# Output projection of two batches, tile by tile, inside an attention loop

### What is the reference?

```python
x = x + layernorm(attention(layernorm(x)))      # x: 4 x 1024 x 256, 16 heads of 16
x = x + layernorm(ffn(layernorm(x)))            # ffn chooses one of 9 paths for each row

def attention(x):
    xd = (x @ W_down).reshape(b, t, h, s)
    ...                                         # keys, queries, values of each head
    out = softmax(queries @ keys) @ values      # per head, 1024 x 1024
    return out.reshape(b, t, e) @ W_unify + b_unify

def ffn(x):
    x_mixed = mix(x)                            # each row with its two neighbours
    idx = argmax(tanh(x_mixed @ Wo1 + bo1) @ Wo2 + bo2)
    ...                                         # the chosen path's two matmuls
    return layernorm(x + collapsed)
```

### What was edited?

Sixteen of the 32 tiles (128 rows each) of the output projection, those of batches 0 and 1, move into attention: one or two where one group's accumulators have been read and the next group's products have not begun, in groups 4 to 13. They are made in banks 6 and 7 themselves, VectorE adds the bias and hands the bank back. The layer norms, residuals and features of these batches follow on VectorE and GpSimd between later groups; the features of batch 0 move from ScalarE to VectorE. `comb` holds more of the intermediate results, so the buffers of `projected` and `xfs` move. TensorE's and GpSimd's loops over the pairs are unrolled. Behind attention the order of the remaining projections and of batch 0's first steps is new.

```diff
+TILES_BEHIND = {4: 2, 5: 1, 6: 2, 7: 1, 8: 2, 9: 2, 10: 1, 11: 2, 12: 1, 13: 2}
+EARLY = 2
...
-        Y_BANK = [k % 8 for k in range(12)] + [4, 5, 2, 3]
+        Y_BANK = [0, 1, 2, 3, 4, 5, 2, 3]
...
 # VectorE
+            def early_tile(i, c):
+                b, t = divmod(i, TILES)
+                dve.wait_ge(y_done, i + 1)
+                dve.tensor_tensor(projected(b)[:, t, :], bank(6 + c)[:, 0:E], bu[:, 0, :], ALU.add).then_inc(y_read, 1)
...
+            def divide(q):
+                n, g = divmod(q, GROUPS)
+                sums(n, g, q == 0)
+                if q == min(TILES_BEHIND):
+                    dve.wait_ge(bu_loaded, 16)
+                for c in range(TILES_BEHIND.get(q, 0)):
+                    early_tile(TILE_BASE[q] + c, c)
+                if q == GROUPS * NPAIR - 1:
+                    dve.wait_ge(w_ffn, 16 * W_FFN_COUNT)
+                    attended(2, 0)
+                inverses(n, g)
+                quotients(n, g, n == 0)
+                if g == GROUPS - 1:
+                    turn_back(n)
+            for q in range(GROUPS * NPAIR):
+                divide(q)
+                if q == LAST_TILE[0]:
+                    attended_stats(0)
+                if q == LAST_TILE[0] + 1:
+                    first_residual(0)
+                    residual_stats(0, True)
+                if q == LAST_TILE[0] + 2:
+                    feature_shift(0)
+                if q == LAST_TILE[1]:
+                    attended_stats(1)
+                if q == LAST_TILE[1] + 1:
+                    first_features()
+                    first_residual(1)
+                    residual_stats(1)
+            attended(2, 1)
             mix(0)
-            for k in range(4):
-                attended(3, k)
-            first_residual(1)
-            residual_stats(1)
+            attended(2, 2)
+            attended(2, 3)
+            attended(3, 0)
+            attended(3, 1)
             route(0)
+            attended(3, 2)
+            attended(3, 3)
...
 # TensorE
                     pe.wait_ge(acc_read, CHUNKS * (GROUPS * n + g) - CHUNKS + c + 1)
+                    tiles = TILES_BEHIND.get(GROUPS * n + g - 1, 0)
+                    if tiles > c:
+                        pe.wait_ge(y_read, TILE_BASE[GROUPS * n + g - 1] + c + 1)
...
+            def early_tile(q, c):
+                i = TILE_BASE[q] + c
+                b, t = divmod(i, TILES)
+                pe.wait_ge(comb_ready, U * (b + 1))
+                pe.wait_ge(acc_read, CHUNKS * q + c + 1)
+                for u in range(U):
+                    ins = pe.matmul(bank(6 + c)[:, 0:E], comb[:, U * b + u, t * P:(t + 1) * P], wvu[:, u, :],
+                                    start=u == 0, stop=u == U - 1)
+                ins.then_inc(y_done, 1)
...
                     scores(n, JH * m, first)
                     scores(n, JH * m + 1, first)
+                    if m % KT == 1 and tiles > 1:
+                        early_tile(left, 1)
                     if behind:
                         products(*behind, 0, first)
                     scores(n, JH * m + 2, first)
                     scores(n, JH * m + 3, first)
                     if behind:
                         products(*behind, 1, first)
+                    if m % KT == 0 and tiles:
+                        early_tile(left, 0)
...
-            with pe.Fori(1, NPAIR) as n:
+            for n in range(1, NPAIR):
                 step(n, False)
...
-            for b in range(3):
-                for k in range(4):
-                    attended(b, k)
-            pe.wait_ge(consts, ALL_MADE + 5)
-            pe.wait_ge(y_read, 4 * 2)
+            attended(2, 0)
+            pe.wait_ge(acc_read, CHUNKS * GROUPS * NPAIR)
             for u in range(U):
                 turn(0, u)
-            for k in range(4):
-                attended(3, k)
+            for k in (1, 2, 3):
+                attended(2, k)
+            attended(3, 0)
             hidden(0)
+            attended(3, 1)
             route(0)
-            pe.wait_ge(y_read, 4 * 2 + 2)
+            attended(3, 2)
+            attended(3, 3)
+            pe.wait_ge(y_read, y_count(2, 1))
...
```

More of the change, by code:

```diff
@@ L43 @@
 HALVES, HT = 2, TILES // 2
+TILES_BEHIND = {4: 2, 5: 1, 6: 2, 7: 1, 8: 2, 9: 2, 10: 1, 11: 2, 12: 1, 13: 2}
+EARLY = 2
+TILE_BASE = {}
+for _q in range(B * U * 2):
+    TILE_BASE[_q] = sum(v for k, v in TILES_BEHIND.items() if k < _q)
+assert sum(TILES_BEHIND.values()) == EARLY * TILES
+LAST_TILE = [min(q for q in TILES_BEHIND if TILE_BASE[q] + TILES_BEHIND[q] >= TILES * (b + 1)) for b in range(EARLY)]
 FULL = PP - 1
@@ L161, in build @@
         rest = place[:, CHUNKS * words:CHUNKS * words + 2 * U * CHUNK].rearrange("p (k t) -> p k t", t=CHUNK)
-        ysb = part([P, TILES, E], start=0)
-        xfs = [part([P, TILES, E]) for _ in range(2)]
+        xfs = [comb[:, U:2 * U, :].rearrange("p u (t e) -> p (u t) e", e=E), part([P, TILES, E], start=0)]
         xfT = part([P, U, T + 2])
@@ L182, in projected, with y_count @@
         def projected(b):
-            if b == 0:
-                return ysb
-            return comb[:, U * (b - 1):U * b, :].rearrange("p u (t e) -> p (u t) e", e=E)
-        Y_BANK = [k % 8 for k in range(12)] + [4, 5, 2, 3]
+            at = (NPAIR - U, 0, 0, U * 2)[b]
+            return comb[:, at:at + U, :].rearrange("p u (t e) -> p (u t) e", e=E)
+        Y_BANK = [0, 1, 2, 3, 4, 5, 2, 3]
+        def y_count(b, k):
+            return EARLY * TILES + 4 * (b - EARLY) + k + 1
         consts = sem("consts")
@@ L237, in build @@
         comb_ready = sem("comb_ready")
+        bu_loaded = sem("bu_loaded")
         y_done = sem("y_done")
@@ L273, in build @@
         W_ATTN = 2 + 3 * U
-        W_FFN_COUNT = 2 + U + 2 + 3 + 2 + 2 + 2 + 2
+        W_FFN_COUNT = 2 + U + 2 + 2 + 2 + 2 + 2 + 2
         LEVELS = 3
@@ L371, in vectors @@
             def vectors():
-                sp.dma_start(bu[:, 0, :], across(b_unify, P)).then_inc(w_ffn, 16)
+                sp.dma_start(bu[:, 0, :], across(b_unify, P)).then_inc(bu_loaded, 16)
                 sp.dma_start(gam[:, 0, :], across(gamma, P)).then_inc(w_ffn, 16)
@@ L506, in _ @@
             more_constants()
-            with pool.Fori(1, NPAIR) as n:
-                for g in range(GROUPS):
-                    values(n, g, False)
+            every = slice(0, TILES)
+            for q in range(GROUPS * NPAIR):
+                if q < GROUPS * (NPAIR - 1):
+                    values(q // GROUPS + 1, q % GROUPS, False)
+                for b in range(EARLY):
+                    if q == LAST_TILE[b]:
+                        inverse_root(ln_y, b, every)
+                    if q == LAST_TILE[b] + 1:
+                        inverse_root(ln_r, b, every)
             pool.wait_ge(pv_done, GROUPS * KT * NPAIR)
@@ L517, in _ @@
             const(pool.memset(path[0:DM, :], 1.0))
-            every = slice(0, TILES)
             def residual(b, h):
@@ L570, in sequence @@
                     residual(b, 0)
-            for b in range(2):
-                inverse_root(ln_y, b, every)
-                inverse_root(ln_r, b, every)
             for b in range(B):
@@ L772, in _ @@
                 act.sem_inc(stored[h], 16)
-            for h in range(HALVES):
-                features(0, h)
             act.wait_ge(consts, ALL_MADE + 5)
@@ L975, in turn_back @@
                 dve.transpose(comb[:, bass.ds(n, 1), :].rearrange("p n t -> p (n t)"), num[:, :]).then_inc(comb_ready, 1)
[L977 to L982, removed]
             for c in range(CHUNKS):
                 dve.wait_ge(parts_stored[c], 16 * 2 * PARTS * B)
[L986 to L991, removed]
             def xt(b, t):
@@ L1003, in link @@
                 dve.wait_ge(dstep, steps[0] + steps[1])
+            def early_tile(i, c):
+                b, t = divmod(i, TILES)
+                dve.wait_ge(y_done, i + 1)
+                dve.tensor_tensor(projected(b)[:, t, :], bank(6 + c)[:, 0:E], bu[:, 0, :], ALU.add).then_inc(y_read, 1)
             def attended(b, k):
-                dve.wait_ge(y_done, 4 * b + k + 1)
+                dve.wait_ge(y_done, y_count(b, k))
                 dve.tensor_tensor(projected(b)[:, 2 * k:2 * k + 2, :],
-                                  bank(Y_BANK[4 * b + k]).rearrange("p (t e) -> p t e", e=E),
+                                  bank(Y_BANK[4 * (b - EARLY) + k]).rearrange("p (t e) -> p t e", e=E),
                                   bu[:, :, :].broadcast_to([P, 2, E]), ALU.add).then_inc(y_read, 1)
             def attended_stats(b):
-                dve.wait_ge(y_read, 4 * b + 4)
+                dve.wait_ge(y_read, TILES * (b + 1) if b < EARLY else y_count(b, 3))
                 statistics(ln_y, b, every, lambda t: projected(b)[:, t, :])
@@ L1041, in feature_shift, with first_features @@
                                          ALU.mult).then_inc(xf_shift, 1)
+            def first_features():
+                dve.wait_ge(xf_shift, 1)
```

(42 more changed lines are left out.)

### What did one profiled run look like?

How to read it: one execution, slowest core, us unless ns; L and a number is a source line. 1 busy time by engine, 2 the same in 40 slices (tenths; PEclk the granted TensorE clock), 3 DMA queues, 4 the chain that set the end, 5 groups by cost and what they waited for, 6 DMA issues and landing times.

```text
span 832.6 us, 18217 instructions
## 1 busy us (share of the span) xinstructions
PE 739.2 (89%) x7196; PEld 344.7 (41%) x7200; DVE 304.7 (37%) x694; ACT 630.1 (76%) x811; POOL 137.9 (17%) x146
## 2 busy tenths in 40 slices
PE   3888499999999999999999999999978997999870
PEld 2444133333333333333333333333754755657360
DVE  6698611011011101100110110111865678676674
ACT  3777389999999999999999999997045453573411
POOL 6344230000000000000000000001110244442333
PEclk9999779999999999999999999999979999999995
DMA  5549584266347336514632651500000000001011
GB/s 154 170 152 202 178 153 62 27 91 82 62 49 89 51 39 77 71 29 53 77 44 33 77 68 25 60 0 0 1 0 1 2 0 26 26 1 50 2 50 51
DMA packets 43918, 49.61 MB, mean 60 GB/s; under 512 B 9334, under 2 KB 31295, under 8 KB 43879
## 3 DMA queue, kind: packets, MB, share of 16 engines
q1 hardware_dynamic: 42470, 48.55, 34.2%
q10 hardware_dynamic: 1408, 0.57, 0.3%
HBM read 31.93 MB, written 17.17 MB: 59 GB/s over the span
## 4 chain that ended last, share of the span: by engine, by line
PE 61%; DVE 14%; ACT 10%; issue 9%; DMA 2%; SPq 1%; POOL 1%; another core or an unknown queue 1%; ACTq 0%; POOLq 0%; DVEq 0%
PE psum L1336 23%; PE psum L1320 21%; ACT region L662 7%; PE psum L1453 5%; PE psum L1244 3%; PE psum L1426 2%; DVE region L1049 2%; PE psum L1376 2%; DMA qk_parts<-comb 2%; PE psum L1399 1%; DVE ln_v_stats L795 1%; PE psum L1256 1%; DVE vall L1084 1%; DVE ln_t_stats L795 1%; PE psum L1390 1%
## 5 line engine op out<-in xcount | busy, mean ns | idle before, releaser
L662 ACT ACTIVATE region<-psum 128x1024 f32<-128x1024 f32 x512 | 469.8, 1142 | 8.8 <-PE psum L1320 8.6
L1320 PE MATMUL psum<-region 99*32 99x512 bf16 x4096 | 270.6, 381 | 6.3 <-issue 5.6
L1336 PE MATMUL psum<-region 128*32 128x512 f32 x2048 | 270.4, 600 | 3.1 <-ACT region L662 0.8
L1320 PEld LDWEIGHTS psum<-region 99*32 99x32 bf16 x4096 | 117.3, 96 | 218.8 <-issue 152.2
L959 DVE STREAM_TRANSPOSE region<-psum 128x512 f32<-128x512 f32 x32 | 22.9, 717 | 424.0 <-PE psum L1336 424.0
L1336 PEld LDWEIGHTS psum<-region 128*32 128x32 f32 x2048 | 53.8, 109 | 88.8 <-ACT region L662 55.1
L502 POOL COPY region<-vall 128x512 f32 (+1 forms) x16 | 11.8, 741 | 402.2 <-PE psum L1336 402.2
L1453 PE MATMUL psum<-w,vall 128*128 128x256 f32 x320 | 70.9, 380 | 0.0
L1426 PE MATMUL psum<-region,w 128*128 128x512 f32 x128 | 62.7, 613 | 5.3 <-DVE vall L1084 5.3
L1453 PEld LDWEIGHTS psum<-w,vall 128*128 128x128 f32 x320 | 60.6, 190 | 10.6 <-issue 2.4
L743 ACT ACTIVATE region<-region,shift_v,ln_v_rstd 128x256 f32<-128x256 f32 x32 | 16.6, 590 | 56.1 <-DVE shift_v L1133 56.1
(11 more groups left out here) (145 smaller groups left out, 597.6 us busy)
## 6 DMA issues: line engine op xcount, KB each, us to landing
region<-qk_parts SPq DMA_DIRECT2D x192, 128.0 KB
qk_parts<-comb SPq DMA_DIRECT2D x48, 256.0 KB, 3.2
xall<-in_L_attn_x SPq DMA_DIRECT2D x8, 512.0 KB, 3.5
out<-region SPq DMA_DIRECT2D x8, 512.0 KB, 2.9
w<-in_L_ffn_W SPq DMA_DIRECT2D x1, 512.0 KB
w<-in_L_ffn_W SPq DMA_DIRECT2D x2, 256.0 KB
shift_parts<-zeros SPq DMA_DIRECT2D x1, 384.0 KB, 2.3
region<-shift_parts SPq DMA_DIRECT2D x14, 24.0 KB
```

The costliest lines, as they stand in the source:

```text
L662: act.activation(probs[:, s % PROBS, :], bank(2 * SLOT[s], 2), ACT.Exp, scale=SCALE).then_inc(exp_done, 1)
L1320: ins = pe.matmul(bank(2 * SLOT[s] + c)[strip:strip + 32, :], krows[g][0:ROWS, j, kt * P + strip:kt * P + strip + 32], qrows[g][0:ROWS, j, ...
L1336: ins = pe.matmul(bank(6 + c)[j * 32:(j + 1) * 32, :], vst[g][:, kt, j, :], probs[:, (m * JH + j) % PROBS, c * CHUNK:(c + 1) * CHUNK], sta ...
```

### How fast was the old version?

| what | value |
|---|---|
| time, median of 3 (lowest to highest) | 834.37 us (833.22 to 836.68) |
| profiled execution: time, span | 834.3 us, 832.6 us |
| TensorE matmul busy | 739.2 us, 89% of the span |
| ScalarE busy | 630.1 us, 76% |
| VectorE busy | 304.7 us, 37% |
| GpSimd busy | 137.9 us, 17% |
| exponentials (L662) | 469.8 us for 512, each 128x1024 |

### What happened to the run time?

New time over old: 0.9927, so faster.

The changed kernel takes 829.41 us (median of 9 executions, 825.12 to 830.5) where the kernel before takes 834.52 us (median of 9): a ratio of 0.9927, with 0.9909 to 0.9946 as its 95% interval. It is faster by 5.1 us, the way that was forecast, by less than a third of the 16 us, and outside the range of 810 to 827 us.

The account below looks back on a forecast made before the run. The prediction took ScalarE's exponentials to set the pace in attention, with a prologue behind it where nothing overlaps. It summed 834.4 - 24 (prologue) + 8 (tiles in attention) = 818 us, range 810 to 827 us.

Parts of the forecast that it names:

- the 16 us: Whole kernel: the forecast gain, from 834.4 us down to 818 us.
- behind attention nothing overlapped: From attention's last products to turning batch 0's choices: 50.8 us of prologue, falling to about 27 us, some 24 us saved.
- VectorE's norms would hide inside attention: Inside attention: VectorE is mostly idle there, so its layer norms should hide; no cost was put on them.
- writing out the loop would be worth little: TensorE's loop in attention: unrolling gains little, since ScalarE hardly waits at the loop's turns; no size given.
- the price of a tile in attention: TensorE's stream in attention: early tiles, about 0.87 us each, exceed the spare time and starve ScalarE, 8 us in all.
- two finished scores in stock: Attention: ScalarE has two finished scores waiting, while TensorE has some 0.5 us to spare in every step.
- 0.7 us of spare time together: Attention, two tiles in successive steps: 1.75 us meets about 0.7 us spare, starving ScalarE about 1.1 us, six times.
- the forecast's sum: Whole kernel: 834.4 - 24 + 8 = 818 us.
- only shift: Stages behind the prologue: they merely move earlier, with no change in length forecast.

### Why was the prediction wrong?

**What was right.** The forecast said that behind attention nothing overlapped, and that moving two batches' projection and norms away would shorten the way from attention's last products to the turning (a transposition) of batch 0's routing choices, from which the later stages run, from 50.8 to about 27 us. It was 24.9 us. It also said that VectorE's norms would hide inside attention: with the tiles' matmuls left out and all of VectorE's and GpSimd's work kept, ScalarE's 512 exponentials took 471.8 us without a gap in the timeline (469.4 us in the kernel before with only the loop written out), and the kernel took 811.18 us, where it took 829.41 us with the tiles and 835.13 us before. And it held that writing out the loop would be worth little: alone, that gave a ratio of 0.9985 (0.9972 to 0.9999).

**The step that failed** is the price of a tile in attention: "1.75 us meets spare time of about 0.7 us, so ScalarE should starve for about 1.1 us, six times; a single tile should cost about 0.3 us, four times", 8 us in all. Measured: 1.81 us for two tiles (0.84 + 0.97), 0.85 us for one, 14.3 us for the 16. The main cause of the small gain is that every early tile stops the exponentials for most of the time that it takes TensorE, so that 14.3 of the 25.9 us won are paid back. The mechanism was the forecast one; three sizes of that step were off:

- A tile took 0.87 us by the rows of the projection behind attention, where such tiles follow one another. Between score and product matmuls that use strips of 32 columns it takes 1.18 us; for 16 tiles that is 5.0 us more, most of the 6.3 us by which this step was short. With half of each tile's matmuls left out it took 0.74 us, so about 0.30 us is a fixed part for each tile, paid twice in a row where there are two. The Trainium skill ("TensorEngine Tiling (Array Packing)", Key Properties) states that changing the tiling mode drains TensorE; the 0.30 us fits that, for there and back, but no run shows the drain apart from the tile.
- The spare time was read from TensorE's waits, about 0.5 us in each step. Those waits stand before the products, which must wait for the exponentials. What matters is how long before ScalarE needs them the next scores are ready. The forecast had ScalarE with two finished scores in stock; where the tile went in, the next one would have been ready just 0.35 us ahead.
- Two tiles in successive steps were given 0.7 us of spare time together. The first tile used the 0.35 us that there was, and the second still cost 0.97 us: at 1.18 us each they found about 0.55 us. And TensorE's waits in attention added up to 50.9 us before and after alike, while ScalarE lost 17.7 us: a sum of waits isn't a store that can be drawn on at one place.

The price follows the matmuls: gaps of 0.84 to 0.97 us with whole tiles, 0.40 to 0.54 us with half of each tile's matmuls (817.09 us against 835.13 us), no gap in the timeline without them. By itself this step leaves the time inside the forecast range of 810 to 827 us: with the two measured terms the forecast's sum is 834.4 - 25.9 + 14.3 = 822.8 us. Most of the way from there to the 830.5 us of the profiled execution is what follows.

**What was not foreseen.** In the profiled execution 3.4 us more went to four gaps in the exponentials inside groups of heads, where TensorE stood still for up to 1.66 us without waiting for another engine. Two further executions of the same kernel lost 1.5 and 1.7 us so; the kernel before with its loop written out, and the changed one with half of each tile or without the tiles' matmuls, showed none in their one profile each. The longest gap of ScalarE began just after a burst of loads, as the windows show (window, length, busy us of PE, PEld, DVE, ACT and POOL, clock, DMA share, GB/s):

```profile
511.00:514.00 3.00, 3.00 (x40) 1.20 (x44) 0.00 (x0) 3.00 (x4) 0.00 (x0) 1.00 1.07 117
514.00:515.20 1.20, 1.19 (x20) 0.37 (x15) 0.00 (x0) 1.20 (x2) 0.00 (x0) 1.00 0.34 38
515.20:517.20 2.00, 0.71 (x10) 0.01 (x2) 0.00 (x0) 1.22 (x2) 0.00 (x0) 1.00 0.00 0
```

TensorE was short of instructions there: in three executions all seven such stops ended 1.35 to 1.49 us after a 16 KiB packet of the instruction queue had landed, and these packets started 17.6 to 19.8 us after the one before, each just as a burst ended. In the kernels without stops no packet in attention came more than 17.5 us after the one before. That the burst held the packet up is argued, not shown, as no run took the bursts away. The forecast had written-out code as nearly free; alone it was. The Trainium skill ("Runtime: NRT & Kernel Launch", Instruction fetch mechanics) says that an engine fetches its instructions in blocks of 16 KiB over a DMA queue of its own and that crossing a block's end is mostly hidden; the trace agrees on the blocks (57 packets, 0.93 MB) and, for the loop written out alone, on the hiding; in the changed kernel it was not hidden seven times in three executions.

The forecast also let the stages behind "only shift". In the profiled execution they took 2.8 us longer, of which 2.7 us were two hidden layers at a lower granted clock (6.31 and 5.40 us instead of 5.33 and 3.70 us). Two other executions of the same kernel took 5.40 and 3.70, and 5.11 and 3.70 us, and came out at 825.0 us. That part varies from one execution to the next, and a kernel without early tiles had it too (6.62 and 5.40 us with the loop alone written out).

Put together, in the profiled execution's terms: -25.9 us in the prologue, +14.3 us for the tiles, +3.4 us for the stops inside groups, +2.8 us behind, and 1.4 us of smaller parts, make -4.0 us, where -24 and +8 us had been forecast.

### What carries over to other kernels?

Before work is put into the stream of an engine that feeds the one at its limit, read from the timeline how long ahead of need its next result is ready at that very place; the sum of its waits doesn't say that. Price the work as it runs between its new neighbours: a short full-array tile among matmuls in column strips cost 1.18 us here instead of 0.87 us. Where code is written out, read the packets of the instruction queue when an engine stops without another to wait for. The gain behind a saturated stage can be sized well from its rows, but what is moved into the stage is paid for the most part once the small spare time is gone.

### What did the hardware show that was not expected?

- A full-array tile between 32-column strip matmuls took 0.30 us of TensorE beyond its matmuls (1.18 us for four, 0.74 us for two).
- Writing out the loop's seven iterations raised the fetched instructions from 0.34 to 0.93 MB, and alone cost nothing measurable. The changed kernel, with the same 0.93 MB, had stops of up to 1.66 us whose number varied between executions; each ended 1.35 to 1.49 us after an instruction packet that came 17.6 us or more after the one before.
- After a wait of 2.0 us TensorE was granted a mean clock of 0.66 in one execution (part of the stretch at 0.50, the 1.2 GHz level) and 1.00 in another at the same place of the same program, and the same eight matmuls took 5.40 or 3.70 us.
